# A four-layer sequence model in one kernel: a new order of pieces in the second stretch, and three parts of the beginning interleaved

**Profile.** One profiled execution on the slowest core, in us unless ns is written; L12 is line 12 of the kernel. 1 busy time (PEld: TensorE's weight loads), 2 busy tenths in 40 slices (PEclk: granted clock), 3 DMA queues, 4 the chain that ended last, 5 costly groups with the idle time before them and its releaser, 6 DMA issues. The chain is left out here.

```text
span 4770.8 us, 67380 instructions
## 1 busy us (share of the span) xinstructions
PE 3934.5 (82%) x21236; PEld 2722.7 (57%) x21236; DVE 3169.0 (66%) x5066; ACT 2565.3 (54%) x3413; POOL 2128.3 (45%) x1344
## 2 busy tenths in 40 slices
PE   3899999968788888888888888888888866569998
PEld 2776667534455554555555555545555544458887
DVE  4444444422788889888898888898887889711111
ACT  1677677613556556565566565565665644223222
POOL 1000000000455564654655645646546457468886
PEclk7999999978888888988888888899888866689999
DMA  2355556761211221221221112212211111068886
GB/s 87 99 154 169 161 169 178 221 191 45 65 56 56 65 62 54 65 67 50 61 65 58 56 52 69 63 54 65 66 50 58 41 45 42 29 176 223 217 226 165
DMA packets 320473, 464.32 MB, mean 97 GB/s; under 512 B 32521, under 2 KB 200714, under 8 KB 309754
## 3 DMA queue, kind: packets, MB, share of 16 engines
q1 hardware_dynamic: 278458, 340.21, 24.1%
q0 software_dynamic: 41664, 119.73, 9.4%
HBM read 364.39 MB, written 106.73 MB: 99 GB/s over the span
## 5 line engine op out<-in xcount | busy, mean ns | idle before, releaser
L1101 POOL TENSOR_TENSOR m_dBx<-dtx,m_B 128x1024 f32<-128x1024 f32 x512 | 1206.3, 2360 | 1225.4 <-DVE m_h L1363 1224.8
L1576 ACT ACTIVATE bank<-m_dt,A 128x512 f32<-128x512 f32 x1024 | 695.8, 689 | 1018.3 <-DVE m_h L1363 1016.3
L1363 DVE TENSOR_TENSOR_SCAN m_h<-bank,m_dBx 128x512 f32<-128x512 f32 x1024 | 1193.4, 1208 | 63.5 <-ACT bank L1576 40.8
L1811 PE MATMUL bank<-ident,m_h 128*128 128x128 f32 x4096 | 679.9, 317 | 267.3 <-DVE m_acc L1376 248.0
L1811 PEld LDWEIGHTS bank<-ident,m_h 128*128 128x128 f32 x4096 | 551.7, 163 | 510.6 <-DVE m_h L1363 177.3
L1376 DVE SCALAR_TENSOR_TENSOR m_acc<-bank,m_CT,m_acc 128x512 f32<-128x512 f32 x960 | 668.6, 739 | 225.1 <-PE bank L1811 223.0
L1705 PE MATMUL bank<-f_xT,gu_w 128*128 128x512 f32 x1280 | 640.5, 648 | 3.7 <-issue 2.0
L1705 PEld LDWEIGHTS bank<-f_xT,gu_w 128*128 128x128 f32 x1280 | 261.0, 215 | 281.0 <-issue 267.6
L595 PE MATMUL t_bank<-t_T,t_V 128*16 128x128 f32 (+3 forms) x6144 | 396.5, 279 | 0.0
L1055 POOL MEMSET half<- 128x4 f32 x1 | 0.1, 101 | 836.0 <-issue 836.0
L595 PEld LDWEIGHTS t_bank<-t_T,t_V 128*16 128x16 f32 (+3 forms) x6144 | 313.1, 118 | 82.9 <-issue 78.2
(11 more groups left out here) (221 smaller groups left out, 5948.3 us busy)
## 6 DMA issues: line engine op xcount, KB each, us to landing
m_B<-b_rows SPq DMA_DIRECT2D x256, 256.0 KB, 3.3
t_T<-pad_coefficients SPq DMA_DIRECT2D x192, 304.0 KB, 3.6
gu_w<-in_gu_w SPq DMA_DIRECT2D x160, 256.0 KB, 3.8
convolved<-t_result SPq DMA_DIRECT2D x96, 256.0 KB, 2.4
t_conv<-convolved SPq DMA_DIRECT2D x96, 256.0 KB, 3.8
gated<-t_gated SPq DMA_DIRECT2D x96, 256.0 KB, 3.6
f_h<-gated SPq DMA_DIRECT2D x16, 1536.0 KB, 9.5
out<-f_x SPq DMA_DIRECT2D x32, 512.0 KB, 4.2
```

The costliest lines, as they stand in the source:

```text
L1101: nc.gpsimd.tensor_tensor(m_dBx[:, part, :], dtx[:, part, :], m_B[:, n % 2, :].unsqueeze(1).to_broadcast([P, HALF, L]), ALU.mult)\
L1363: nc.vector.tensor_tensor_scan(m_h[n % 2][:, j, :], decay_bank[k % RING_A][:, :], m_dBx[:, j, :], 0.0, ALU.mult, ALU.add).then_inc(scanned, 1)
L1576: nc.scalar.activation(decay_bank[k % RING_A][:, :], m_dt[r][:, j, :], ACT.Exp, scale=A[:, j, n:n + 1])\
L1811: last = nc.tensor.transpose(ph.psum("h", n, i)[:, j * P:(j + 1) * P], m_h[n % 2][:, j, i * P:(i + 1) * P], ident[:, :])
```

**Timings so far.**

| | before |
|---|---|
| median of 3 runs (lowest to highest) | 4774.01 us (4772.47 to 4775.48) |
| the profiled execution, its span | 4772.76 us, 4770.8 us |
| busy: TensorE, VectorE, ScalarE, GpSimd | 82%, 66%, 54%, 45% |
| 0 to 40 us: TensorE, VectorE busy | 11.88, 13.62 us |
| 80 to 120 us: TensorE, VectorE busy, granted clock | 15.12, 25.45 us, 0.60 |
| 2240 to 2560 us: TensorE, VectorE, ScalarE, GpSimd busy, granted clock | 267.19, 274.80, 182.63, 186.70 us, 0.87 |

**Task.**

```python
x = x + toeplitz_unit(layernorm(x))   # u = silu(x u_w); v = silu(x v_w); a small network makes
                                      # coefficients per position; v is convolved with them; u * conv; o_w
x = x + mixture_16(layernorm(x))      # 2 shared and 16 routed experts (top 2), dense; silu(g) * up, down
x = x + scan(layernorm(x))            # W_in, causal convolution, dt, B, C; h = dA h + dBx over 512 steps, 16 states
x = x + mixture_8(layernorm(x))       # 8 experts, top 2, 512 hidden

# the position network of toeplitz_unit (R = 128, n = 512, D1 = 768)
h = pos_idx @ pos_w + pos_b
for w, b in layers:                   # three layers
    h = relu(srms(h)) @ w + b
coefs = relu(srms(h)) @ out_w + out_b # then times a decay 0.99 ** position
```

**Modification.** In the first stretch the position network loses its block and runs inside the Toeplitz unit: its buffers lie in the array of values of the second group, x and xn (now four sequences deep) lie in the ring of Toeplitz tiles, the loops over pairs of sequences are written out, and each engine goes through one common series of 20 steps. The bias and decay of the coefficients become one VectorE operation that reads PSUM. In the second stretch the order of the bank list and the steps of most pieces are changed, and the outputs of the next sequence become four tiles instead of two pairs.

```diff
 # first stretch, VectorE (ScalarE, GpSimd and TensorE likewise)
+            dve.wait_ge(w_in[0], 32)
+            for at in range(B + 4):
+                if at < B:
+                    statistics(at)
+                if at == 1:
+                    first_rows()
+                    squares(0)
+                if at in (2, 4, 6, 8):
+                    activate_rows(at // 2 - 1)
+                if at in (3, 5, 7):
+                    next_rows((at - 3) // 2)
+                    squares((at - 1) // 2)
+                if 9 <= at < 9 + NCG:
+                    decayed_rows(at - 9)
+                if 1 <= at <= B:
+                    normalise(at - 1)
+                if at >= 4:
+                    add_bias(0, 0, at - 4)
 ...
 # TensorE
+            pe.wait_ge(w_in[0], 32)
+            pe.wait_ge(p_loaded, 16 * 8)
+            for at in range(1, B + 4):
+                if at in (3, 5, 7):
+                    layer_rows((at - 3) // 2)
+                if at in (2, 4, 6, 8):
+                    turn_active(at // 2 - 1)
+                if 9 <= at < 9 + NCG:
+                    coefficients(at - 9)
+                if at <= B:
+                    turn_x(at - 1)
+                if 3 <= at < 3 + B:
+                    pe.wait_ge(xnT_out, KE * (at - 2) + 1)
+                    values(0, 0, at - 3)
 ...
 # SyncE
+            for b in range(2):
+                load_x(b)
+            for dst, src in p_consts:
+                sp.dma_start(dst, src).then_inc(p_loaded, 16)
+            for b in range(2, 4):
+                load_x(b)
             load_weights(0, 0)
+            for b in range(4, B):
+                sp.wait_ge(xn_done, (b - 3) * NT + 1)
+                load_x(b)
 ...
 # second stretch, the bank list
-                      [("xc", 0), ("xc", 1), ("out", 0), ("out", 1), ("xc", 2),
-                       ("xT", 0), ("xT", 1), ("xc", 3), ("logits", 0)]
-                      + [(w, j) for j in range(3) for w in ("g", "up")]
+                      [("xc", 0), ("xc", 1), ("xc", 2), ("xc", 3), ("xT", 0), ("xT", 1), ("out", 0), ("out", 1),
+                       ("logits", 0)]
+                      + [(w, j) for j in range(4) for w in ("g", "up")]
 ...
-                      + [("res", j) for j in range(NB)] + [("mxT", 0), ("mxT", 1), ("o", 0), ("o", 1)], ahead=1)
+                      + [("res", j) for j in range(NB)] + [("mxT", 0), ("mxT", 1)]
+                      + [("o", i) for i in range(NT)], ahead=1)
 ...
 # TensorE's pieces by step of a turn
+                    if at in (0, 1):
+                        run(b, ("xc", at), enter, t, 1 - r, at)
                     if at == 3:
-                        run(b, ("xc", 0), enter, t, 1 - r, 0)
-                        run(b, ("xc", 1), enter, t, 1 - r, 1)
+                        run(b, ("xc", 2), enter, t, 1 - r, 2)
+                        run(b, ("xc", 3), enter, t, 1 - r, 3)
                     if at == 4:
+                        for k in range(KE):
+                            run(a, ("xT", k), transpose_x, f0, t, t, "xT", k)
                         run(d, ("out", 0), leave, t, 1 - r, 0)
                     if at == 5:
                         run(d, ("out", 1), leave, t, 1 - r, 1)
-                        run(b, ("xc", 2), enter, t, 1 - r, 2)
 ...
-                    if at == 22:
-                        run(b, ("dt", 3), step_size, t, 3)
-                        run(a, ("down", 0), down, t, 0)
-                    if 23 <= at < 26:
-                        run(a, ("down", at - 22), down, t, at - 22)
-                    if 26 <= at < 30:
-                        run(s, ("res", at - 26), residual, t, r, at - 26)
-                    if at == 30:
+                    if at == 19:
+                        run(b, ("dt", 3), step_size, t, 3)
+                    if 20 <= at < 24:
+                        run(a, ("down", at - 20), down, t, at - 20)
+                    for j in {24: (0, 1), 25: (2,), 26: (3,)}.get(at, ()):
+                        run(s, ("res", j), residual, t, r, j)
+                    if at == 28:
                         for k in range(KE):
                             run(a, ("mxT", k), transpose_x, m, t, t, "mxT", k)
-                        run(a and more(t), ("o", 0), outputs, t, 0)
-                    if at == 31:
-                        run(a and more(t), ("o", 1), outputs, t, 1)
+                    if 28 <= at < 32:
+                        run(a and more(t), ("o", at - 28), outputs, t, at - 28)
 ...
 # ScalarE's copies of xc (the first two stay at step 4)
-                    if at == 6:
+                    if at == 5:
                         copy_xc(t - 1, 2)
                         copy_xc(t - 1, 3)
```

More of the change, by code:

```diff
@@ L46 @@
 SHIFT = P - PQ
[L49 to L187, removed]
@@ L212, in toeplitz_unit, with part @@
         result = sb("t_result", [P, RING_C, CB // 2, P])
[L213 to L216, removed]
-        moments = sb("t_moments", [P, 2, NT, 2])
-        shifted = sb("t_shifted", [P, 2, NT])
-        rstd = sb("t_rstd", [P, 2, NT])
+        T_flat = T[:, :, :, :].rearrange("p r a f -> p (r a f)")
+        x, xn = (T_flat[:, k * 4 * NT * E:(k + 1) * 4 * NT * E].rearrange("p (r i e) -> p r i e", r=4, e=E)
+                 for k in range(2))
+        later = V[1][:, :, :].rearrange("p c j -> p (c j)")
+        taken = [0]
+        def part(size):
+            taken[0] += size
+            return later[:, taken[0] - size:taken[0]]
+        padded = part(NCG * ROW).rearrange("p (g r) -> p g r", r=ROW)
+        p_h, square, active = (part(NT * R).rearrange("p (i n) -> p i n", n=R) for _ in range(3))
+        activeT = part(L)
+        p_decay = part(L)
+        out_w = part(D1)
+        layer_w, layer_b = (part(3 * R).rearrange("p (k n) -> p k n", n=R) for _ in range(2))
+        first_w, first_b = part(R), part(R)
+        positions = sb("t_positions", [P, NT])
+        out_b = sb("t_out_b", [P, NCG])
+        norm = sb("t_norm", [P, NT])
+        rms = sb("t_rms", [P, NT])
+        inverse = sb("t_inverse", [P, NT])
+        stats = sb("t_stats", [P, 4, NT, 6])
+        moments = sb("t_moments", [P, 4, NT, 2])
+        shifted = sb("t_shifted", [P, 4, NT])
+        rstd = sb("t_rstd", [P, 4, NT])
         v_w = sb("t_v_w", [P, 2, KE, P])
@@ L231, in toeplitz_unit @@
         NV = len(conv_bank)
+        turn_bank = conv_bank
+        pT, p_out = u_bank[0], (u_bank[0], u_bank[1])
+        pH = u_bank[1][:, :].rearrange("p (i n) -> p i n", n=R)
         const_in = sem("t_const_in")
+        p_loaded = sem("p_loaded")
+        h_ready = sem("p_h_ready")
+        squared = sem("p_squared")
+        summed = sem("p_summed")
+        rooted = sem("p_rooted")
+        p_step = sem("p_step")
+        active_ready = sem("p_active")
+        turned = sem("p_turned")
+        turned_out = sem("p_turned_out")
+        layer_done = sem("p_layer_done")
+        coef_done = sem("p_coef_done")
+        zeroed = sem("p_zeroed")
+        decayed = sem("p_decayed")
+        p_stored = sem("p_stored")
         half_set = sem("t_half_set")
         zero_set = sem("t_zero_set")
-        x_in = [sem(f"t_x_in{r}") for r in range(2)]
+        x_in = [sem(f"t_x_in{r}") for r in range(4)]
         stat_done = sem("t_stat")
@@ L399, in _ @@
             pool.wait_ge(half_set, 1)
-            with pool.Fori(0, B // 2) as pair:
-                for r in range(2):
-                    pool.wait_ge(var_done, (2 * pair + r + 1) * NT)
-                    pool.sem_inc(passed, 1)
-                    nc.gpsimd.tensor_scalar(shifted[:, r, :], moments[:, r, :, 1], LN_EPS, None,
-                                            ALU.add).then_inc(eps_added, 1)
-                    pool.wait_ge(eps_added, 2 * pair + r + 1)
-                    nc.gpsimd.tensor_tensor(rstd[:, r, :], shifted[:, r, :], half[:, :], ALU.pow)\
-                        .then_inc(rstd_done, 1)
+            nc.gpsimd.memset(padded, 0.0).then_inc(zeroed, 1)
+            for b in range(B):
+                r = b % 4
+                pool.wait_ge(var_done, (b + 1) * NT)
+                if b >= 4:
+                    pool.wait_ge(xn_done, (b - 3) * NT + 1)
+                nc.gpsimd.tensor_scalar(shifted[:, r, :], moments[:, r, :, 1], LN_EPS, None, ALU.add)\
+                    .then_inc(eps_added, 1)
+                pool.wait_ge(eps_added, b + 1)
+                nc.gpsimd.tensor_tensor(rstd[:, r, :], shifted[:, r, :], half[:, :], ALU.pow).then_inc(rstd_done, 1)
         @block.vector
@@ L414, in _, with statistics @@
                 dve.sem_inc(s, 1)
[L415 to L433 removed]
+            def statistics(b):
+                r = b % 4
+                dve.wait_ge(x_in[r], 16 * (b // 4 + 1))
+                for i in range(NT):
+                    nc.vector.bn_stats(stats[:, r, i, :], x[:, r, i, :]).then_inc(stat_done, 1)
+                dve.wait_ge(stat_done, (b + 1) * NT)
+                if b >= 4:
+                    dve.wait_ge(xn_done, (b - 3) * NT + 1)
```

(181 more changed lines are left out.)

127 lines of the change are left out of this document (45 added, 82 removed).

**Outcome.** New time over old: 1.0051, so slower.

The changed kernel takes 4800.84 us (median of 5 runs, 4798.36 to 4803.63) against 4775.48 us (4772.47 to 4781.10) of the kernel before: a ratio of 1.0051, with a 95% interval of 1.0036 to 1.0066. It is 25 us slower where 95 us faster was forecast. The profiled execution spans 4796.6 us.

A forecast was written before the change was run, and what follows sets the result against it. Chains of short waits were taken to bound the beginning, and VectorE, mostly waiting for TensorE's state transposes, the second stretch. 4774 - 50 (beginning) - 45 (second stretch) = 4679 us, range 4600 to 4732 us.

The forecast's parts named there:

- The beginning: First stretch: three chains of short waits run as one pipeline, convolution starts near 124 us, not 174.12: 50 us gained.
- 20 steps of 5.5 us: Pipeline ahead of the convolution: 3.67 us transposes plus 1.8 us values per step on TensorE, 110 us in all.
- some 13 us of loads: Start of the kernel: time allowed for the loads ahead of the 20-step pipeline.
- the 3.67 us of transposes: TensorE's transposes in each step of the beginning's pipeline, at the low clock.
- The tail of a turn: Second stretch: one output tile in each of four steps, not two ahead of the states, where the wait was 2.85 us.
- The first steps of a turn: Second stretch: out 0 reuses xc 2's bank, copied only in the next step; a cost inside the 3 us net.
- a net gain of 3 us per turn: Second stretch: gains less costs in each turn, over some 15 full turns 45 us.
- The strongest way to the other side: New bank order holds TensorE before the states: 6 us lost in 16 turns, 4820 us; slower by over 0.2%: chance 0.05.
- Input products of the scan put "into the idle first steps": Second stretch: xc moves into a turn's idle first steps; a gain inside the 3 us net per turn.

**Why the prediction was wrong.**

**What decided.** The change was forecast to gain 50 us at the beginning and 45 us in the second stretch. The beginning gained: with it alone the kernel took 4730 us against 4775. The second stretch lost 73.5 us (2914.9 to 2988.4 us from the first to the last scan). The main cause is the new order of the first steps of a turn, which puts products that aren't ready in front of the work that the scan needs. Its largest part is out 0, the first product of the leaving sequence, in front of the transposes of the states that VectorE sums in step 5: VectorE waits 7.4 us there in every turn in place of 0.3. Out 0 now uses the bank of xc 2 (the third input product of the scan), which ScalarE empties only behind exponentials that wait for the scan of step 5. Copying xc 2 and xc 3 one step earlier gave back 42 us of it. Two more waits were taken away alone: doing the statistics of the entering sequence one step earlier gave 17 us, and weighing the router's experts one step behind their exponential 21 us. With the three together the kernel took 4704.65 us, 96 us less than as changed, and 70 us less than before the change.

**The beginning: right in its number, in part by luck.** The prediction added 20 steps of 5.5 us to some 13 us of loads and put the start of the convolution near 124 us; it started at 124.39 us. Errors cancelled in this sum. VectorE began at 16.71 us. It ended the last values at 119.17 us, so a step took 5.1 us. Then the convolution waited some 5 us more for its first Toeplitz tiles, a term that the sum did not have. The reason for 5.5 us was wrong too: it took the 3.67 us of transposes for one sequence, but these are 16 transposes, two sequences, so a step holds 1.8 us of them at the low clock, and after the change 1.0 to 2.0 us. What keeps the steps long is that the engines follow each other: TensorE still waited 2.13 us for VectorE's normalised sequence ahead of the transposes that begin at 105.03 us. Between 80 and 120 us TensorE's granted clock was 0.89 in place of 0.60, with TensorE busy for 29.91 us in place of 15.12. Of the 50 us, 45 arrive at the end.

**The tail of a turn: right.** One output tile per step in place of two: VectorE's waits in steps 26 to 31 fell from 5.1 to 2.4 us a turn.

**The first steps of a turn: the step that failed.** The prediction named the bank of out 0 and its late copy, but priced it with the rest as a net gain of 3 us per turn. That term failed: the second stretch lost 4.6 us per turn (73.5 / 16), and the wait of step 5 alone grew by some 7 us. Before, out 0 began 2.0 us ahead of the scan of step 5 and took 3.72 us; after, it began 3.6 us behind the scan's start and took 5.74 us (2340.54 against 2336.92 us). Of the 5.6 us by which it is later, 2.0 us are the copy of xc 2: with the copies moved, out 0 began 1.6 us behind the scan's start. The rest the prediction did not name: the transposes xT of the entering sequence, moved from step 6 to step 4, now stand ahead of out 0, and they wait for the copy of xc 0, and so for GpSimd's gate (the product on GpSimd that the outs multiply), which that copy waits for. That rest is read from the traces; no run took it away. The parts of the loop could be read from the code beforehand: out 0's bank leads back through ScalarE's copy and decays to the scan of the same step, and out 0 stands in TensorE's queue ahead of the states for the sum of the same step, so VectorE, ScalarE and TensorE pass in turn. The strongest way to the other side, a loss of 6 us a turn with 4820 us, was close to what happened, and a chance of 0.05 was too little for it.

**Input products of the scan put "into the idle first steps": half right.** VectorE's wait in step 6 went from 1.8 us to almost none. But an earlier product needs its bank and its data earlier too, and three such needs weren't earlier: the copies of xc 2 and xc 3, the statistics of the entering sequence (GpSimd waited 3.37 us for them in one turn) and the exponential (VectorE waited 2.44 us for it in the same turn):

```profile
2367.80 0.22 DVE L1242 TENSOR_REDUCE r_total<-r_gap 128x4 f32<-128x64 f32 x1 [2.44 <-ACT r_gap L1518]
```

One engine's wait holds all that stands behind it in its queue. The Trainium skill, page "Perfetto Trace Analysis", section "Tensor Engine Instruction (MATMUL, LD_WEIGHTS)", says that ScalarE, VectorE and GpSimd take their instructions strictly in order; the trace agrees, with ScalarE's copy of xc 2, whose product had been ready for more than 5 us (2334.58 us), standing until 2339.91 us behind two decays (L1573, 2338.16 and 2339.28).

**What stays open.** Even with the copies, the statistics and the weighing all moved, the wait of step 5 is 4.6 us a turn. Moving both outs one step later moved the wait (0.7 us in step 5, 5.4 us in step 6) and gained 18 us. Which place would free the scan of the outs altogether wasn't found. VectorE's waits in steps 14 to 24 grew too, from 7.4 to 10.2 us a turn, and no run took them away. Nor was it traced why the three moves together give 16 us more than their sum of 80. That the gate comes earlier with the earlier statistics does not explain it: in the turns compared it ends 0.2 us ahead of the scan of step 5 with the copies moved alone and with all three (2319.53 and 2319.73 us, 2295.70 and 2295.90 us).

**What to carry to other kernels.**

Where products share a small ring of banks, moving one earlier moves a need for a free bank earlier too: for each moved piece, write down who empties its bank, what stands ahead of that copy in its engine's queue, and whether that waits for the very step which the piece now holds up. Price each such loop by itself before netting it against the gain. When a reordering loses, look for the step of the loop that got a new long wait, and move what feeds it by one step; here two copies a step earlier were worth 42 us.

**What the runs showed of the hardware.**

A wait of TensorE costs twice when its clock falls with it. In the changed kernel out 0 took 5.74 us, and out 1, the same 16 matmuls, 3.62 us right behind it. The stretches of both, with the granted clock behind the five busy times:

```profile
2340.50:2346.00 5.50, 5.46 (x16) 4.50 (x17) 0.00 (x0) 1.44 (x3) 1.17 (x1) 0.62 0.20 51
2346.90:2350.40 3.50, 3.50 (x19) 3.08 (x18) 3.50 (x5) 0.39 (x1) 0.00 (x0) 1.00 0.00 0
```

Out 0 ran with a granted clock of 0.62, so mostly at the lower level of 1.2 GHz, and out 1 at 2.4 GHz; before out 0 TensorE had waited 2.02 and 1.40 us. So about 2.1 us of the 7.60 us for which VectorE stood in this step are the clock, an estimate from 5.74 less 3.62 us.

A wait ahead of it alone does not decide this. In the kernel before, out 0 came behind a wait of 2.34 us and took 3.72 us, at a granted clock of 1.00. With the copies, the statistics and the weighing all moved, two neighbouring turns had the same wait of 2.48 us ahead of xT and out 0 right behind it; out 0 took 3.65 us in the one, at a granted clock of 1.00, and 5.34 us in the other, at 0.68:

```profile
2296.45 1.21 PE L1693 MATMUL bank<-ident,f_act 128*128 128x128 f32 x8 [2.48 <-ACT m_xc L1500]
2297.50 3.65 PE L1787 MATMUL bank<-y_w,m_xs 128*128 128x256 f32 x16
...
2482.20 1.21 PE L1693 MATMUL bank<-ident,f_act 128*128 128x128 f32 x8 [2.48 <-ACT m_xc L1500]
2483.25 5.34 PE L1787 MATMUL bank<-y_w,m_xs 128*128 128x256 f32 x16
```

The Trainium skill, page "TensorE: Matmul & The Clock Gate", section "HAM oscillation — how this bites in real kernels", describes a kernel in which waits for DMA between bursts of matmuls put the clock back, so that the next burst starts cold. The changed kernel's trace agrees, with 5.74 against 3.62 us behind waits for another engine; the rows just above show that not every such wait does it.
